# Four shared units after the expert tiles, the fourth one between the last attention batches, and the normalisation one tile at a time

**Profiler page.** The page is one execution under the profiler, slowest core; times in us unless marked ns, Lnnn a source line. Parts: engine busy times, 40 slices in busy tenths (PEclk is TensorE's granted clock), DMA queues, the critical chain, the costliest instruction groups (busy, mean ns, idle before and its releaser), DMA issues.

```text
span 312.6 us, 6976 instructions
## 1 busy us (share of the span) xinstructions
PE 297.0 (95%) x2229; PEld 271.3 (87%) x2229; DVE 233.8 (75%) x675; ACT 202.1 (65%) x450; POOL 164.4 (53%) x170
## 2 busy tenths in 40 slices
PE   8899899999999879999999999999999999999994
PEld 8677677689999879999989989989999999998861
DVE  4998975786456655897797797887977777774582
ACT  3687688542223316978888888789788887785402
POOL 3658877777777230285455454544654445556100
PEclk9999999999999969999999999999999999999999
DMA  7914643113569320377876866866787877741598
GB/s 210 299 58 127 188 160 120 52 63 102 159 187 362 94 68 2 118 220 235 251 229 208 266 199 212 266 200 224 250 269 253 270 259 243 238 119 54 175 389 260
DMA packets 40532, 59.85 MB, mean 191 GB/s; under 512 B 5360, under 2 KB 24432, under 8 KB 40272
## 3 DMA queue, kind: packets, MB, share of 16 engines
q1 hardware_dynamic: 35696, 49.44, 51.5%
q0 software_dynamic: 4800, 9.97, 8.9%
HBM read 45.24 MB, written 15.17 MB: 193 GB/s over the span
## 4 chain that ended last, share of the span: by engine, by line
PE 62%; DVE 21%; ACT 8%; issue 5%; DMA 1%; POOL 1%; SPq 0%; DVEq 0%
PE bank L1148 10%; PE bank L939 9%; PE bank L940 8%; PE bank L941 8%; DVE xT_lo L858 5%; PE bank L1067 5%; DVE wide L869 4%; ACT qT_all L506 3%; PE bank L1099 3%; PE bank L1076 2%; PE bank L1005 2%; ACT xT_hi L521 2%; PE bank L1101 2%; DVE xT_lo L863 2%; PE bank L1121 2%
## 5 line engine op out<-in xcount | busy, mean ns | idle before, releaser
L376 POOL DMA_INDIRECT result<-h_sb,wide x86 | 84.3, 980 | 91.0 <-ACT h_sb L538 76.8
L939 PE MATMUL bank<-xT_hi 128*128 128x256 f32 x258 | 83.7, 324 | 4.4 <-DVE xT_lo L863 3.9
L1148 PE MATMUL bank<-down,wide 128*128 128x128 f32 x516 | 78.3, 275 | 0.2 <-DVE wide L869 0.2
L532 ACT ACTIVATE gate_sb<-bank,down 128x256 f32<-128x256 f32 x129 | 59.8, 471 | 23.8 <-PE bank L941 23.0
L370 POOL DMA_INDIRECT slot_x<-wide,slot x64 | 62.9, 983 | 22.1 <-issue 18.1
L869 DVE SCALAR_TENSOR_TENSOR wide<-bank,down,gate_sb 128x256 f32<-128x256 f32 x129 | 60.2, 478 | 17.9 <-ACT gate_sb L532 16.0
L941 PE MATMUL bank<-xT_hi,xT_lo 128*128 128x256 f32 x258 | 72.9, 282 | 0.0
L940 PE MATMUL bank<-xT_lo,xT_hi 128*128 128x256 f32 x258 | 72.8, 282 | 0.0
L1148 PEld LDWEIGHTS bank<-down,wide 128*128 128x128 f32 x516 | 68.1, 191 | 0.4 <-DVE wide L869 0.4
L939 PEld LDWEIGHTS bank<-xT_hi 128*128 128x128 f32 x258 | 49.3, 191 | 7.7 <-DVE xT_lo L863 7.7
L858 DVE TENSOR_TENSOR xT_lo<-up,xT_hi 128x768 fp32r<-128x768 f32 x43 | 41.0, 953 | 14.2 <-ACT xT_hi L521 14.2
(11 more groups left out here) (127 smaller groups left out, 498.8 us busy)
## 6 DMA issues: line engine op xcount, KB each, us to landing
up<-in_expert SPq DMA_DIRECT2D x43, 384.0 KB, 3.4
down<-in_expert SPq DMA_DIRECT2D x43, 259.0 KB, 3.6
wide<-slot_x SPq DMA_DIRECT2D x43, 132.0 KB
wide<-result SPq DMA_DIRECT2D x8, 512.0 KB, 6.9
out<-x_all SPq DMA_DIRECT2D x8, 256.0 KB, 2.9
slot_x<-in_pads SPq DMA_DIRECT2D x12, 132.0 KB
x_all<-in_x SPq DMA_DIRECT2D x3, 512.0 KB, 6.2
wide<-wide SPq DMA_DIRECT2D x3, 512.0 KB, 3.8
```

What stands on the lines that cost most here:

```text
L376: nc.gpsimd.indirect_dma_start(result, bass.IndirectOffsetOnAxis(ap=xs_sb[j % ROW_RING][:, s, D:D + 1].bitcast(u32), axis=0), ys_sb[:, j % ...
L532: nc.scalar.activation(egate[:, m % 4, :], bank[UP_BANKS[m % 4]][:, 0:SLOTS], ACT.Gelu, bias=e2_sb[j % WEIGHT_RING][:, CR + c:CR + c + 1]) ...
L939: mm(dst, w_high, x_high, start=True, stop=False)
L1148: last = mm(bank[u][:, s * D:(s + 1) * D], eact[:, u, c, s * P:(s + 1) * P], e2_sb[j % WEIGHT_RING][:, W_DOWN + c * D:W_DOWN + (c + 1) * D ...
```

**Starting point.**

- time, median of 3 runs: 311.82 us (311.73 to 313.17)
- the profiled execution: 314.37 us, its span 312.6 us
- PE busy: 297.0 us, 95%
- DVE busy: 233.8 us, 75%
- ACT busy: 202.1 us, 65%
- POOL busy: 164.4 us, 53%
- the states of attention batch 6 end on PE: 108.5 us
- first product of expert tile 0: 117.91 us
- first shared product after the tiles: 286.71 us
- the eight loads of expert results are issued from: 292.13 us
- last ScalarE copy before the last stores: 308.04 us, 0.60 us long
- granted TensorE clock, as a share of full speed: 1.00 at 100 to 110 us, 0.68 at 110 to 115, 0.64 at 115 to 120, 1.00 afterwards

**Reference program.**

```python
# x: 8 batches of 512 tokens, width 128, float32; T = 512, E = 12, HS = 256, HR = 384
xn = layernorm(x)
# attention without softmax
q, k, v = (mlp(xn, W1, b1, W2, b2) for each of q, k, v)      # mlp: gelu(x @ W1 + b1) @ W2 + b2
scores = (q @ k.T) / sqrt(128 * 256) * tril(ones(T, T))
attn = layernorm(scores @ v) * ln_w + ln_b
# mixture of experts, on the same xn
ys = geglu(xn @ Ws1 + bs1) @ Ws2 + bs2                       # shared expert: a * gelu(g)
w = top-2 of (xn @ Wr + br) / 1.5, softmax over the two
yr = sum over the two chosen experts of w_e * (geglu(xn @ We1[e] + be1[e]) @ We2[e] + be2[e])
return x + attn + (ys + yr)
```

**Patch.** The shared units in front of the attention go from five to three. A fourth (unit 3) is split: its two halves of up products stand on PE between the last two attention batches, and its down product behind the attention. Units 4 to 7 follow the expert tiles. The transposes of the first slot rows, which stood ahead of the last attention batch, come last, behind that down product. ScalarE normalises one token tile in each of the expert tiles 3 to 34, between its second and third gate, in place of four in every third tile; VectorE's add and bias follow every fourth tile. VectorE takes the rows of tile j-1 inside tile j, in place of those of tile j-2 at its start, and the moments of the first half of the attention move into tile 0. At the end TensorE sums two batches (0 and 4) and VectorE six, and the orders of loads and stores change.

```diff
@@ -62,23 +62,24 @@
 UP_BANKS = (4, 5, 6, 7)
 
 
-AHEAD = 5
+AHEAD = 4
 PAIRS = ((6, 7), (0, 1), (4, 5))
 SETS = ((0, 1, 2, 3), (4, 5, 6, 7))
 STATS_AT = {1: 7}
-MOMENTS_AT = {2: 1}
-SHIFT_AT = {1: 0, 5: 1}
-NORMAL_AT = {2: 0, 5: 1, 8: 2, 11: 3, 14: 4, 17: 5, 20: 6, 23: 7}
-ADD_AT = {j + 1: b for j, b in NORMAL_AT.items()}
-BIAS_AT = {j + 2: b for j, b in NORMAL_AT.items()}
+MOMENTS_AT = {0: 0, 3: 1}
+SHIFT_AT = {2: 0, 8: 1}
+
+NORMAL_FROM = 3
+ADD_AT = {NORMAL_FROM + (b + 1) * TPB: b for b in range(BATCH)}
+BIAS_AT = {j + 2: b for j, b in ADD_AT.items()}
 
 EARLIER = AHEAD + 2 * BATCH
-SUMMED = {1: EARLIER + 4, 3: EARLIER + 7, 5: EARLIER + 9, 6: EARLIER + 11, 7: EARLIER + 13}
-
-SUMS = (0, 2, 4)
+SUMMED = {1: EARLIER + 3, 2: EARLIER + 6, 3: EARLIER + 9, 5: EARLIER + 12, 6: EARLIER + 14, 7: EARLIER + 16}
+
+SUMS = (0, 4)
 SUM_BANK = 4
-LOADS = (1, 0, 3, 2, 5, 4, 6, 7)
-STORES = (1, 3, 0, 5, 2, 6, 4, 7)
+LOADS = (1, 2, 3, 0, 4, 5, 6, 7)
+STORES = (1, 2, 3, 0, 5, 6, 4, 7)
 
 
 C_ID = 0
@@ -241,6 +242,19 @@
         def ready(g):
 
             return GROUPS[g][0] + GROUPS[g][1]
+
+        def shared_banks(b, c):
+
+            if b < AHEAD - 1:
+                return bank[4 + c], bank[c]
+            if b == AHEAD - 1:
+                return bank[4 + 2 * c], bank[5 + 2 * c]
+            return bank[4 + c], bank[6 + c]
+
+        def down_bank(b):
+            if b < AHEAD - 1:
+                return bank[2 + b % 2]
+            return bank[3 - max(0, b - AHEAD) % 2]
 
         def over_tiles(ap):
             return ap.unsqueeze(1).to_broadcast([P, TPB, D])
@@ -486,7 +500,7 @@
                 act.wait_ge(d_g, n + 1)
                 if b:
                     act.wait_ge(d_act, n - CS + 1)
-                nc.scalar.activation(gate_sb[:, c, :], bank[4 + c][:, :], ACT.Gelu,
+                nc.scalar.activation(gate_sb[:, c, :], shared_banks(b, c)[0][:, :], ACT.Gelu,
                                      bias=bcol[:, B_S1 + CS + c:B_S1 + CS + c + 1]).then_inc(d_gate, 1)
 
             def keys_out(b, at):
@@ -499,15 +513,13 @@
                 act.wait_ge(c_o, b + 1)
                 nc.scalar.activation(batch(o_all, b), bank[at][:, :].rearrange("p (t d) -> p t d", d=D), ACT.Copy).then_inc(c_out, 1)
 
-            def attention_normal(b):
-                n = [b in s for s in SETS].index(True)
+            def attention_normal(t):
+                n = [t // TPB in s for s in SETS].index(True)
                 act.wait_ge(c_shift, n + 1)
-                for t in range(b * TPB, (b + 1) * TPB):
-                    last = nc.scalar.activation(o_all[:, t, :], o_all[:, t, :], ACT.Identity, bias=shift[:, t:t + 1],
-                                                scale=rstd[:, t:t + 1])
-                last.then_inc(c_on, 1)
-
-            for b in range(AHEAD):
+                nc.scalar.activation(o_all[:, t, :], o_all[:, t, :], ACT.Identity, bias=shift[:, t:t + 1],
+                                     scale=rstd[:, t:t + 1]).then_inc(c_on, 1)
+
+            for b in range(AHEAD - 1):
                 for c in range(CS):
                     shared_gate(b, c)
             keys_out(0, 7)
@@ -542,26 +554,31 @@
             for b in range(BATCH):
                 if b + 2 < BATCH:
                     keys_out(b + 2, PAIRS[(b + 2) % 3][1])
-                if b == BATCH - 2:
-                    act.wait_ge(d_a, CS * AHEAD)
+                if b == BATCH - 3:
+                    act.wait_ge(d_a, CS * (AHEAD - 1))
                     weight_high(0)
-                if b == BATCH - 1:
-                    rows_high(0)
+                elif b == BATCH - 2:
+                    shared_gate(AHEAD - 1, 0)
+                elif b == BATCH - 1:
+                    shared_gate(AHEAD - 1, 1)
                 attention_out(b, PAIRS[b % 3][1])
+            rows_high(0)
             for j in range(EXPERT_TILES):
                 if j + 1 < EXPERT_TILES:
                     weight_high(j + 1)
+                if j + 1 == EXPERT_TILES:
+                    weigh_rows(j - 2)
                 expert_gate(j, 0)
                 if j + 1 < EXPERT_TILES:
                     rows_high(j + 1)
-                if j >= 2:
-                    weigh_rows(j - 2)
-                if j + 1 == EXPERT_TILES:
+                    if j >= 2:
+                        weigh_rows(j - 2)
+                else:
                     weigh_rows(j - 1)
                 expert_gate(j, 1)
+                if 0 <= j - NORMAL_FROM < TILES:
+                    attention_normal(j - NORMAL_FROM)
                 expert_gate(j, 2)
-                if j in NORMAL_AT:
-                    attention_normal(NORMAL_AT[j])
             weigh_rows(EXPERT_TILES - 1)
 
             def sum_out(n):
@@ -717,12 +734,11 @@
 
             def shared_product(b, c):
                 n = CS * b + c
-                at = c if b < AHEAD else 6 + c
                 dve.wait_ge(d_a, n + 1)
                 dve.wait_ge(d_gate, n + 1)
                 if b >= 2 and c == 0:
                     dve.wait_ge(d_y, b - 1)
-                nc.vector.scalar_tensor_tensor(shared_act[:, b % 2, c, :], bank[at][:, :], bcol[:, B_S1 + c:B_S1 + c + 1],
+                nc.vector.scalar_tensor_tensor(shared_act[:, b % 2, c, :], shared_banks(b, c)[1][:, :], bcol[:, B_S1 + c:B_S1 + c + 1],
                                                gate_sb[:, c, :], ALU.add, ALU.mult).then_inc(d_act, 1)
 
             adds = [0]
@@ -743,7 +759,7 @@
                 dve.wait_ge(d_y, b + 1)
                 dve.wait_ge(x_add, last_add[b])
                 added(b, nc.vector.tensor_tensor(batch(x_all, b), batch(x_all, b),
-                                                 bank[2 + b % 2][:, :].rearrange("p (t d) -> p t d", d=D), ALU.add))
+                                                 down_bank(b)[:, :].rearrange("p (t d) -> p t d", d=D), ALU.add))
 
             def scores_diag(b, at):
                 dve.wait_ge(c_d, b + 1)
@@ -780,7 +796,7 @@
                 nc.vector.scalar_tensor_tensor(shift[:, at], mean[:, at], -1.0, rstd[:, at], ALU.mult, ALU.mult).then_inc(c_shift, 1)
 
             def add_attention(b):
-                dve.wait_ge(c_on, b + 1)
+                dve.wait_ge(c_on, TPB * (b + 1))
                 nc.vector.tensor_tensor(batch(o_all, b), batch(o_all, b), over_tiles(brow[:, R_LNW:R_LNW + D]), ALU.mult).then_inc(c_w, 1)
                 dve.wait_ge(c_w, b + 1)
                 dve.wait_ge(x_add, last_add[b])
@@ -850,7 +866,7 @@
                 elif b == 1:
                     assign_rows()
             scores_diag(0, 6)
-            add_shared(AHEAD - 1)
+            add_shared(AHEAD - 2)
             scores_diag(1, 0)
 
             def weight_low(j):
@@ -880,27 +896,31 @@
 
             for b in range(BATCH):
                 states_out(b, PAIRS[b % 3][0])
-                if b:
+                if 0 < b < BATCH - 1:
                     attention_stats(b - 1)
                 if b + 2 < BATCH:
                     scores_diag(b + 2, PAIRS[(b + 2) % 3][0])
-                if b == 5:
-                    attention_moments(0)
-                if b == BATCH - 2:
+                elif b == BATCH - 2:
                     weight_low(0)
+                    shared_product(AHEAD - 1, 0)
+                else:
+                    shared_product(AHEAD - 1, 1)
+            attention_stats(BATCH - 2)
             rows_low(0)
             for j in range(EXPERT_TILES):
-                if j >= 2:
-                    expert_rows(j - 2)
                 if j + 1 < EXPERT_TILES:
                     weight_low(j + 1)
                 expert_act(j, 0)
                 if j + 1 < EXPERT_TILES:
                     rows_low(j + 1)
-                if j + 1 == EXPERT_TILES:
+                else:
                     expert_rows(j - 1)
                 expert_act(j, 1)
+                if 0 < j < EXPERT_TILES - 1:
+                    expert_rows(j - 1)
                 expert_act(j, 2)
+                if j == 0:
+                    add_shared(AHEAD - 1)
                 if j in STATS_AT:
                     attention_stats(STATS_AT[j])
                 if j in MOMENTS_AT:
@@ -921,14 +941,16 @@
 
             for b in range(AHEAD, BATCH):
                 if b == BATCH - 1:
+                    add_experts(1)
+                if b >= AHEAD + 2:
                     add_shared(b - 2)
                 shared_product(b, 0)
                 shared_product(b, 1)
+            add_experts(2)
             add_shared(BATCH - 2)
-            add_experts(1)
+            add_experts(3)
             add_shared(BATCH - 1)
-            add_experts(3)
-            for b in range(AHEAD, BATCH):
+            for b in (5, 6, 7):
                 add_experts(b)
 
         @block.tensor
@@ -1041,16 +1063,18 @@
 
             def shared_up(b, c):
                 n = CS * b + c
-                to = c if b < AHEAD else 6 + c
+                gate, to = shared_banks(b, c)
                 at = slice(b * SEQ, (b + 1) * SEQ)
```

(35 more changed lines are left out.)

**Effect.** Run time went down by 2.6%.

| | before | after |
|---|---|---|
| time, median of 4 runs each | 312.04 us (311.73 to 313.17) | 304.34 us (303.65 to 304.73) |
| ratio, 95% interval | | 0.9744 (0.9712 to 0.9777) |
| the profiled execution, its span | 314.37 us, 312.6 us | 304.73 us, 302.9 us |
| states of batch 6 begin on PE | 107.71 us | 99.75 us |
| first product of expert tile 0 | 117.91 us | 110.91 us |

The first shared product is taken from the timeline in both columns (the chain of before counts it from 286.71 us). The kernel became 2.6% faster, 7.7 us by the medians. The two profiled spans differ by 9.7 us: that of before comes from an execution 2.3 us above the median, that of after from one 0.4 us above it. By stage these 9.7 us are 7.0 up to the first expert product, 5.3 in the expert tiles, and 2.6 given back behind them.

A forecast was written before the change was run, and what follows sets the result against it. The prediction took TensorE, busy for 95% of the span, to bound the kernel nearly everywhere. Its terms summed as 311.8 - 6.5 - 3.4 + 2.0 = 303.9 us; it said 304.3 us, range 301.0 to 308.5.

The forecast's parts named there:

- the main cause: Expert tiles: ScalarE normalising a whole batch in 1.64 us ahead of the next weights costs 0.68 us per batch, 5.4 us.
- the term for the tiles: Expert tiles: normalising one token tile at a time takes 6.5 us off.
- one token tile would hide: Expert tiles: about 0.41 us of normalisation fits where ScalarE waited 0.68 us for the third gate's products.
- a second delay: Expert tiles: the tile behind a normalised batch was some 0.35 us long, which VectorE's unchanged adds may keep.
- Front and attention: Before the expert tiles: two shared units leave, 9.0 us less; 5.6 us return behind, so 3.4 us net saved.
- Tail: After the expert tiles: a fourth unit adds 4.5 us, one sum fewer saves 2.6 us; 2.0 us added.
- The case for the other side: Third gate delayed 0.2 us in 32 tiles, clock drop at handover, tail 4 us longer: about 313.5 us; slower 0.04.

**Why the prediction was right.**

The time came out as forecast, 304.34 us for 304.3. The direction and the main cause were reasoned; that the figure was met so closely is luck, because the term for the tiles was too large by 1 to 2 us, that for the front and the attention too small by 2.5 or more, and the errors cancelled.

**The main cause, normalisation in bursts, was named rightly.** ScalarE normalised a whole batch in 1.64 us at the end of every third tile, and the next weights, behind it on ScalarE, came late; the tile took 4.37 us in place of 3.70. With this part of the change alone the kernel took 308.16 us, where the kernel before, run beside it, took 313.65 (ratio 0.982); with everything but this part it took 309.79 (0.989). That one token tile would hide in ScalarE's wait of 0.68 us ahead of the third gate is what the trace after shows: 0.48 us of work and 0.30 us of waiting left. The Trainium skill's page "ScalarE: Activation LUTs", section "Rules for kernel authors", budgets about 0.3 us for an activation and 0.83 ns an element, by which four of 128 elements are estimated at 1.62 us; the trace, with 1.64, agrees. One by itself, which the prediction put at a quarter of that, 0.41 us, took 0.48.

**Its size was 6.5 us in the forecast and 4.4 to 5.3 in the runs.** From the first expert product to the first shared one, the part alone took 4.4 us off (168.56 to 164.15); with whole batches put back into the kernel after, the same stretch went from 163.23 to 168.50. The forecast had counted, beside the 5.4 us, 1.1 us of a second delay as a gain: the tile behind a normalised batch took 4.03 us, 0.34 too much, in eight tiles.

```profile
170.28 0.38 PE L1121 MATMUL bank<-cst,wide 128*128 128x128 f32 x2
...
174.32 0.38 PE L1121 MATMUL bank<-cst,wide 128*128 128x128 f32 x2
```

That delay is VectorE's: its multiply and add of a whole batch, 1.37 us, stand ahead of the low halves that TensorE waits for. They were unchanged, and 0.39 us in eight tiles stayed (0.45 with this part alone).

**Front and attention: forecast 3.4 us, in the profiles 7.0.** This is the step that failed. The prediction took two shared units out of the front, 9.0 us, and set 5.6 us against them behind it: the whole 4.5 of the unit that returned, and about 1.2 for the slot transposes and the split, now exposed. It named TensorE's wait of 1.90 us for the attention state, which the unit fills, and the low clock behind that wait, and its 5.6 us leave next to nothing off for either. The stretch from the states of batch 6 to the first expert product grew only by 1.0 us, from 10.20 to 11.16 (by 1.8 from the 9.35 of the run with the normalisation alone, whose clock recovered earlier). The profiles of other kernels show its parts. With VectorE's moments alone moved out of the way the stretch was 6.99 us: the wait was 1.03 us and the granted clock stayed at 1.00. With the transposes last as well, and the unit still in front, it was 8.65, with two waits of 1.03 us; with the unit in its place 11.16, without these waits. So the shorter wait and the clock gave 3.2 us, the transposes cost 1.7, and the unit 2.5 in place of 4.5.

What the clock gave back differs from one execution to the next. By the medians the moments alone gained 2.25 us, 0.8%, and about half of that only because the clock falls less often: at a full clock the kernel before took 311.9 us, and with the moments moved 310.7 to 311.6. For the clock either part of the change would have done: with the moments left where they were and the unit filling the gap, the wait was 0.53 us, the clock stayed at 1.00 there, and the kernel took 302.76 us, less than with both. Of that, 0.6 us is an early expert tile of 4.32 us, which stands only in kernels that have both.

The transposes in last place are not a mere price either. The first slot rows land at about 108 to 109.5 us, behind a chain of scatters that the shorter front does not speed up; put ahead of the last batch, the transposes held TensorE for 4.09 us and the kernel took 307.54.

The front itself gave 7.96 us in this pair of profiles, where two units are 9.04: the execution of after had a mean granted clock of 0.83 from 10 to 20 us. In the run with the moments left in place, whose clock was 1.00 there, the states of batch 6 begin at 98.30 us, 9.4 before those of before.

**Tail: forecast 2.0 us, measured 2.6 to 2.7.** The last sum ended 23.5 us behind the first shared product in place of 21.6, as counted; the rest lies in the stores behind it, 4.65 us in place of 3.96 from the last copy to the end.

**Why the sum held all the same.** In the profiles the terms make 7.0 + 5.3 - 2.6 = 9.7 us, more than the 7.7 of the medians. The profiled execution of before had lost time to its clock, 0.68 and 0.64 from 110 to 120 us, and stood 2.3 us above its median; against that of the run with the normalisation alone, whose clock recovered by 115 us, the first expert product came 5.9 us earlier, not 7.0. So the forecast gave 1 to 2 us too much to the tiles, 2.5 or more too little to the front and the attention, and 0.6 too little to the tail.

**The case for the other side** needed a third gate delayed by 0.2 us in 32 tiles; no such delay is in the trace, where tiles without VectorE's adds, but for the early one, stay at 3.70 us.

**What to carry to other kernels.**

A side job that an idle engine does in bursts is to be cut to the size of the wait that the engine has in every round, and placed in that wait: here 0.48 us in one of 0.68 cost nothing, where 1.64 us in one go cost 0.68 every time. The delay in the round behind it was another engine's and stayed: look for what holds each round before counting it as a gain. Work moved from ahead of a stage into its waits costs only what the waits don't cover; but look at once for what the earlier start now meets, here rows behind a chain of scatters whose last one started at 102.7 to 104.3 us in all eight kernels, with three, four or five units in front. When two parts of a change remove the same wait, try each without the other. And a wait that a row shows, with what the clock did behind it, belongs into the sum with a price.

**What the runs showed of the hardware.**

The granted clock stood at two levels. In the kernel before it was 0.50 in each slice of 1 us from 112 to 118 us, and 1.00 up to 111 and from 119 on; in the attention the pairs of products followed each other by 0.43 us at the lower level (the rows below) and by 0.22 us at the upper one (111.21 and 111.44 us), so the 0.68 from 110 to 115 us is a mean of the two.

```profile
116.34 0.64 PE L1099 MATMUL bank<-v_all,s_all 128*128 128x128 f32 x2
116.77 0.63 PE L1101 MATMUL bank<-s_all,qT_all 128*128 128x128 f32 x2
```

The Trainium skill's page "TensorE: Matmul & The Clock Gate", section "Part 1", found only half and full rate among this gate's events in the kernels measured there; the trace before agrees, with 0.50 and 1.00.

In the last attention batches the clock fell behind waits of TensorE of 1.90 us (means of 0.68 and 0.66 from 110 to 115 us, in the kernel before and in that with the normalisation alone changed) and of 4.09 us (0.83 from 105 to 115 us, with the transposes ahead of the last batch), and did not behind waits of 1.03 and 0.53 us. The length of the wait alone does not decide it. In the front it fell to 0.50 behind a wait of 1.13 us in the profile of after (from 12 to 14 us), and behind waits of 0.74 us in the kernel before with the moments alone moved (38 to 40 us) and of 0.71 us in the kernel after with whole batches normalised (37 to 40 us); the kernel before had a wait of 0.71 us in the same place, and its clock stayed at 1.00. These falls come in some executions of a kernel and not in others: the four runs of after, two of them with a mean clock of 0.997 or 0.998 and two at 0.992 and 0.989, lie between 303.65 and 304.73 us, and the four of the kernel after with the moments left in attention batch 5, all at 0.996 or more, within 0.4 us.
